# Gated linear attention: a unit's two rows in the two halves of the TensorE array, output bias added by GpSimd

## The edit

The weighted values of row 0 go to PSUM partitions 0 to 63 and those of row 1 to partitions 64 to 127, over the same 128 columns; before, both went to partitions 0 to 63, side by side in columns. ScalarE copies them as 128 x 128 and no longer as 64 x 256. Wo stands twice in SBUF, once in each half of the partitions, and the output projection of each row uses its own half of the array's rows, with its own PSUM bank for the result. The 65th row with the bias goes away. Instead, GpSimd adds bo (spread over all partitions) to the unit's rows of x, after the unit has been normalized and before the residual.

```diff
--- before.py
+++ after.py
@@ -97,7 +97,8 @@
 
         w_qkg = sb("g_w_qkg", [P, 3, DC, KV])
         w_v = sb("g_w_v", [P, DC, KV])
-        w_o = sb("g_w_o", [KV + 1, D])
+        w_o = sb("g_w_o", [P, D])
+        b_o = sb("g_b_o", [P, D])
         b_qkg = sb("g_b_qkg", [P, 3])
         b_v = sb("g_b_v", [P, 2, KV])
         level_mask = sb("g_level_mask", [P, NEAR_W + P])
@@ -120,14 +121,14 @@
         AL = sb("g_AL", [P, 2, 2, NEAR_W + P])
         near = sb("g_near", [P, 2, 2, 32])
         v = sb("g_v", [P, 2, 2, KV])
-        oT = sb("g_oT", [KV + 1, 2, 2, P])
+        oT = sb("g_oT", [P, 2, P])
 
         psT = ps("g_psT", [P, 512])
         psP = ps("g_psP", [P, 512])
         psV = ps("g_psV", [P, 512])
         psL = ps("g_psL", [P, 2, 512])
         psO = ps("g_psO", [P, 512])
-        psW = ps("g_psW", [P, 512])
+        psW = ps("g_psW", [P, 2, 512])
 
         x_dma = [sem("g_x_even"), sem("g_x_odd")]
         w_dma = sem("g_w_dma")
@@ -163,6 +164,7 @@
         oT_done = sem("g_oT_done")
         W_ps = sem("g_W_ps")
         x1_done = sem("g_x1_done")
+        bo_done = sem("g_bo_done")
 
         def load_consts(sp):
             sp.dma_start(ident[:], hbm["ident"]).then_inc(ident_dma, 16)
@@ -171,13 +173,14 @@
                 (w_qkg[:, 2], hbm["L0_attn_Wg"]), (w_v[:], hbm["L0_attn_Wv"]),
             ):
                 sp.dma_start(dst, src.rearrange("(c p) n -> p c n", p=P)).then_inc(w_dma, 16)
-            sp.dma_start(w_o[0:KV, :], hbm["L0_attn_Wo"]).then_inc(w_dma, 16)
-            sp.dma_start(w_o[KV:KV + 1, :], hbm["L0_attn_bo"].rearrange("(a n) -> a n", a=1)).then_inc(w_dma, 16)
+            for r in range(2):
+                sp.dma_start(w_o[r * KV:(r + 1) * KV, :], hbm["L0_attn_Wo"]).then_inc(w_dma, 16)
+            sp.dma_start(b_o[:], hbm["L0_attn_bo"].partition_broadcast(P)).then_inc(w_dma, 16)
             sp.dma_start(b_qkg[:], hbm["attn_bias_cols"]).then_inc(w_dma, 16)
             for r in range(2):
                 sp.dma_start(b_v[:, r, :], hbm["L0_attn_bv"].partition_broadcast(P)).then_inc(w_dma, 16)
             sp.dma_start(level_mask[:], hbm["level_mask"]).then_inc(w_dma, 16)
-        NW = 10 * 16
+        NW = 11 * 16
 
         block = ctx.enter_context(nc.Block())
 
@@ -235,11 +238,21 @@
                         eng.wait_ge(product_done, u * 5 + k + 1)
                         E = E2
 
+            def bias_of(u):
+
+                eng.wait_ge(hn_done, u + 1)
+                rows = x_all[:, bass.ds(u * 2, 2), :]
+                eng.tensor_tensor(rows, rows, b_o[:].unsqueeze(1).broadcast_to([P, 2, D]), ALU.add).then_inc(bo_done, 1)
+
             def body(i, parity, on):
+                if isinstance(i, int) and i == 0:
+                    eng.wait_ge(w_dma, NW)
                 if on(2):
                     rstd_of(i + 2, parity)
                 if on(1):
                     blocks_of(i + 1, 1 - parity)
+                if on(0):
+                    bias_of(i)
             run_skewed(eng, units, LEAD, TAIL, body, DRAIN)
 
         @block.scalar
@@ -285,7 +298,7 @@
             def outputs_of(u, parity):
                 eng.wait_ge(O_ps, u + 1)
                 need(eng, W_ps, u - 1)
-                eng.activation(oT[0:KV, parity], psO[0:KV, 0:2 * P].rearrange("p (b t) -> p b t", b=2), ACT.Copy).then_inc(oT_done, 1)
+                eng.activation(oT[:, parity], psO[:, 0:P], ACT.Copy).then_inc(oT_done, 1)
 
             def body(i, parity, on):
                 other = 1 - parity
@@ -311,8 +324,7 @@
                 last = eng.memset(fac[h][:], 1.0)
                 if h in (8, 32):
                     last.then_inc(setup_v, 1)
-            eng.memset(psL[:], 0.0)
-            eng.memset(oT[KV:KV + 1], 1.0).then_inc(setup_v, 1)
+            eng.memset(psL[:], 0.0).then_inc(setup_v, 1)
 
             def v_of(u, parity):
                 eng.wait_ge(v_ps, u + 1)
@@ -371,7 +383,8 @@
 
             def residual_of(u):
                 eng.wait_ge(W_ps, u + 1)
-                eng.tensor_tensor(x_all[:, bass.ds(u * 2, 2), :], psW[:].rearrange("p (b d) -> p b d", b=2),
+                eng.wait_ge(bo_done, u + 1)
+                eng.tensor_tensor(x_all[:, bass.ds(u * 2, 2), :], psW[:, :, 0:D],
                                   x_all[:, bass.ds(u * 2, 2), :], ALU.add).then_inc(x1_done, 1)
 
             def body(i, parity, on):
@@ -466,14 +479,14 @@
                 eng.wait_ge(v_done, u + 1)
                 need(eng, oT_done, u)
                 for r in range(2):
-                    last = eng.matmul(psO[0:KV, r * P:(r + 1) * P], v[:, parity, r, :], AL[:, parity, r, NEAR_W:NEAR_W + P], start=True, stop=True)
+                    last = eng.matmul(psO[r * KV:(r + 1) * KV, 0:P], v[:, parity, r, :], AL[:, parity, r, NEAR_W:NEAR_W + P], start=True, stop=True)
                 last.then_inc(O_ps, 1)
 
             def project_out(u, parity):
                 eng.wait_ge(oT_done, u + 1)
                 need(eng, x1_done, u)
                 for r in range(2):
-                    last = eng.matmul(psW[:, r * D:(r + 1) * D], oT[:, parity, r, :], w_o[:], start=True, stop=True)
+                    last = eng.matmul(psW[:, r, 0:D], oT[r * KV:(r + 1) * KV, parity, :], w_o[r * KV:(r + 1) * KV, :], start=True, stop=True)
                 last.then_inc(W_ps, 1)
 
             def body(i, parity, on):
```

## What the kernel has to compute

```python
x = x + _L0_attn_ref(_layernorm(x, axis=-1), ...)      # the block that is changed
x = x + _L0_xattn_ref(_layernorm(x, axis=-1), ctx_1024, ctx_1024, ...)
x = x + _L0_ffn_ref(_layernorm(x, axis=-1), ...)

def _gla_forward(hidden_state, Wq, bq, Wk, bk, Wv, bv, Wg, bg, Wo, bo):   # K = V = 64
    q = hidden_state @ Wq + bq
    k = jax.nn.sigmoid(hidden_state @ Wk + bk)
    g = jax.nn.sigmoid(hidden_state @ Wg + bg)
    v = hidden_state @ Wv + bv
    def step(state, inp):
        q_t, k_t, g_t, v_t = inp
        state = state * g_t[:, :, None] + k_t[:, :, None] * v_t[:, None, :]
        out_t = jnp.einsum('bkv,bk->bv', state, q_t)
        return (state, out_t)
    ...
    out = out @ Wo + bo
    return (out, final_state)
```

## The kernel as it stood

| | before |
|---|---|
| median of 3 runs | 1707.56 us |
| profiled execution, its own time | 1707.64 us |
| its span in the profile | 1705.8 us |
| TensorE busy (matmul), whole span | 1577.3 us, 92% |
| VectorE busy | 1357.0 us, 80% |
| ScalarE busy | 1227.1 us, 72% |
| GpSimd busy | 841.5 us, 49% |
| 200 to 300 us, in the first stage: TensorE, VectorE, ScalarE, GpSimd busy | 99.51, 92.98, 64.86, 66.88 us |
| granted TensorE clock, 200 to 300 us | 1.00 |

### Profiler output for the unedited kernel

How to read it: one execution, slowest core, us unless ns; L and a number is a source line. 1 busy time by engine, 2 the same in 40 slices (tenths; PEclk the granted TensorE clock), 3 DMA queues, 4 the chain that set the end, 5 groups by cost and what they waited for, 6 DMA issues and landing times. The chain is left out here.

```text
span 1705.8 us, 73728 instructions
## 1 busy us (share of the span) xinstructions
PE 1577.3 (92%) x27840; PEld 1262.0 (74%) x27840; DVE 1357.0 (80%) x2918; ACT 1227.1 (72%) x2753; POOL 841.5 (49%) x1742
## 2 busy tenths in 40 slices
PE   6999999997999999999999999999999957899997
PEld 5888888885677777777777777777777745778886
DVE  5999999993798888888888888888888876555553
ACT  3666666663888888888888888888888863566664
POOL 4666666661455555555555555555555544111111
PEclk9999999997999999999999999999999987899999
DMA  4540000000011111101111011110111024121221
GB/s 145 163 137 0 0 0 0 0 0 20 20 34 32 37 37 37 35 27 37 37 37 37 25 37 37 37 37 25 37 37 42 31 71 148 52 83 61 85 82 63
DMA packets 71422, 79.47 MB, mean 47 GB/s; under 512 B 8033, under 2 KB 61602, under 8 KB 71330
## 3 DMA queue, kind: packets, MB, share of 16 engines
q1 hardware_dynamic: 69794, 74.05, 14.2%
q0 software_dynamic: 1536, 4.10, 0.7%
HBM read 42.34 MB, written 35.92 MB: 46 GB/s over the span
## 5 line engine op out<-in xcount | busy, mean ns | idle before, releaser
L1054 DVE TENSOR_REDUCE a_nmax<-a_psM 128x8 bf16<-128x1024 f32 x256 | 311.9, 1218 | 105.0 <-PE a_psM L1219 103.7
L877 POOL TENSOR_TENSOR a_parts<-a_parts 128x512 f32<-128x512 f32 x128 | 162.4, 1269 | 240.6 <-ACT a_parts L991 240.6
L981 ACT ACTIVATE a_pT<-a_psE 128x1024 f32<-128x1024 f32 x256 | 252.3, 1060 | 6.8 <-PE a_psE L1248 6.8
L991 ACT ACTIVATE a_parts<-a_psO,a_half_rows 128x256 f32<-128x256 f32 x512 | 202.3, 494 | 71.2 <-DVE a_oT L1070 71.2
L1061 DVE RECIPROCAL a_rden<-a_parts 128x256 f32<-128x256 f32 x128 | 223.5, 1746 | 14.1 <-POOL a_parts L877 10.5
L1272 PE MATMUL a_psA<-a_w_o,a_oT 128*128 128x256 f32 x512 | 144.7, 405 | 29.2 <-DVE x_rows L1076 26.6
L341 DVE TENSOR_TENSOR g_X<-g_X,g_fac 128x256 f32<-128x256 f32 (+1 forms) x384 | 153.7, 400 | 0.8
L1240 PE MATMUL a_psE<-lent_q,a_kT 32*128 32x256 f32 x2048 | 147.1, 400 | 4.3 <-issue 0.9
L1262 PE MATMUL a_psO<-a_pT,a_v 128*32 128x128 f32 x4096 | 139.2, 277 | 7.5 <-ACT a_pT L981 5.6
L1272 PEld LDWEIGHTS a_psA<-a_w_o,a_oT 128*128 128x128 f32 x512 | 87.2, 190 | 65.3 <-issue 47.2
L1204 PE MATMUL a_psE<-lent_w,a_cT 128*128 128x256 f32 x512 | 130.2, 398 | 1.6
(11 more groups left out here) (227 smaller groups left out, 3691.6 us busy)
## 6 DMA issues: line engine op xcount, KB each, us to landing
x_rows<-in_x SPq DMA_DIRECT2D x64, 256.0 KB, 2.9
a_cT<-in_ctx_turned SPq DMA_DIRECT2D x64, 256.0 KB, 2.7
out_x<-x_rows SPq DMA_DIRECT2D x16, 1024.0 KB, 4.9
x_early<-x_rows SPq DMA_DIRECT2D x48, 260.0 KB, 3.0
x_late<-x_rows SPq DMA_DIRECT2D x16, 260.0 KB, 3.4
f_w<-in_L_ffn_w SPq DMA_DIRECT2D x2, 1024.0 KB, 11.3
f_work<-scratch_idx SPq DMA_DIRECT2D x1, 512.0 KB, 6.1
lent_w<-in_L_xattn_Wq SPq DMA_DIRECT2D x1, 256.0 KB, 3.2
```

Of the source, the lines that this page charges most:

```text
L877: eng.tensor_tensor(parts[:, 0], parts[:, 0], parts[:, 1], ALU.add).then_inc(joined, 1)
L981: eng.activation(pT[:, r, 2 * pair:2 * pair + 2], psE[:, 2 * pair:2 * pair + 2].rearrange("p q (k t) -> p q k t", k=4), ACT.Exp).then_inc( ...
L991: last = eng.activation(parts[:, odd, what], psO[:, odd * 2 * P:(odd + 1) * 2 * P], ACT.Copy, scale=half_rows[:, half:half + 1])
L1054: eng.tensor_reduce(out, psM[:].rearrange("p q (k s) -> p q k s", k=4), AX.X, ALU.max, negate=True).then_inc(nmax_done, 1)
```

## Timing with the edit

Slower: a run takes 1.0% more time than it did.

The changed kernel took 1727.66 us (median of 5 runs, 1725.59 to 1730.63), against 1707.56 us before: a ratio of 1.0105, 95% interval 1.0083 to 1.0126. It is slower by about 20 us, about 1% and clear of the noise. The profiled execution took 1727.66 us with a span of 1725.6 us.

What follows compares the result with a forecast made beforehand. The prediction took a TensorE-VectorE loop (output projection, residual, last level, next level products) to set the pace, with VectorE the next limit: 1707.6 - 8.6 (projection wait) + 2 (GpSimd lateness) = 1701 us, range 1689 to 1714 us.

Steps and rivals of the forecast that it cites:

- what bounds the stage: Linear-attention stage: VectorE is the next limit, waiting 0.13 us per unit for the projection, so at most 8.6 us gained.
- the halves overlap: Output projection on TensorE: two projections on different row halves overlap, saving an estimated 0.2 to 0.4 us of 1.13 us.
- the cost of the addition: GpSimd: the 1.27 us addition fits into 1.72 us idle per unit; sometimes delays the next norm scale, costing 2 us.
- The rival sentence: Addition delays GpSimd's norm scales and block factors, or slows VectorE on shared memory, 0.2 us per unit: 1720 us; chance 0.14.
- the idle time that "stays": VectorE ahead of the statistics: 8.6 us of idle time in 35 units has no releaser and remains after the change.

## Afterwards

### Why the prediction was wrong

The forecast was 1701 us, a small gain: TensorE's output projection shrinks, VectorE waits 0.13 us less in each of the 64 units (8.6 us in all), and GpSimd's new addition fits into its idle time at a cost of 2 us. The kernel took 1727.66 us.

**The main cause.** GpSimd's new 128x512 addition (1273 ns) runs at the same time as VectorE's level 0 product (the first of a unit's six level products, 128x256), whose two inputs are both in SBUF, and that product finishes only when the addition is over. In all 34 cases between 150 and 350 us it took 1.12 to 1.39 us and ended 0.28 to 0.29 us behind the addition; in that stretch of the first stage, the mean of the five 128x256 levels rose from 416 to 581 ns, which is 5 x 0.165 = 0.83 us in each unit, all of it on the engine that was nearly the limit already. VectorE was then busy for 200.00 of 200 us. With the addition alone put into the kernel before, the time rose to 1736 us (ratio to the kernel before 1.0126); with the addition alone taken out of the changed kernel, which leaves the bias out of the result, it fell to 1699 us (ratio 0.9918); with a fill of 1165 ns in its place, which writes SBUF but reads none, it was 1700 us and the levels took 417 ns. So the cause is shown, by presence, absence and kind of access.

The Trainium skill has this rule: SBUF — State Buffer, section "Who interferes with whom", says that a VectorE instruction with two SBUF inputs contends with a GpSimd instruction that reads SBUF and not with one that only writes it. The Trainium skill's same page, section "Summary: rules for kernel authors", says that of two such instructions the second one to issue is blocked until the first has finished. The runs agree on all three points: 1.12 us and more beside the addition, 0.41 us beside the fill, and level 0, which starts behind the addition, ends only 0.28 us after it.

**Right: what bounds the stage.** The forecast said that VectorE is the next limit behind the loop of output projection and residual addition, with at most 8.6 us to gain. With the halves alone, without GpSimd's addition, the profile's span fell from 1705.8 to 1697.7 us, by 8.1 us, and the residual addition no longer waited for the projection (4.7 us in 200 us before, 0.0 in that run). The medians of the timed runs differ by more, 12.7 us (1711.67 against 1699.01 us; by the interval of the ratio 9 to 19 us), so 8.6 us as an upper bound may be somewhat low.

**Right: the halves overlap.** The matmuls of the output projection took 0.70 us in place of 1.13 us; the 0.43 us saved lie just above the estimated 0.2 to 0.4 us. The forecast did not count that the product of v with the pair matrix, which now goes to two halves of the partitions, shrinks as well, from 0.65 to 0.44 us. Most of this could not be used, as VectorE stands behind it.

**Wrong: the cost of the addition.** The forecast compared the addition's 1.27 us with GpSimd's 1.72 us of idle time per unit, called it a fit, and took 2 us off the gain for lateness. The comparison of time was sound: with the fill in the addition's place, GpSimd was busy for 179.67 us of 200, longer than in the changed kernel (169.76), and nothing was lost. The failing step was to price the addition by GpSimd's idle time alone, at 2 us, without asking what VectorE does in the same microsecond. Its price was about 28 us: the span is 1697.7 us without it and 1725.6 us with it. Put into the kernel before, it cost 24 us (1711.67 against 1736.11 us). The direct neighbour in order of time was level 0, which reads both its inputs from SBUF. The rival sentence did name a slowing of VectorE on shared memory, at 0.2 us per unit beyond the gain, which gives 1720 us; being slower by over 1% was given a chance of 0.14. That is the right mechanism at too small a size: the levels lost 0.83 us a unit, and the stage 0.30 us net.

The trace of the kernel before already had such a hold-up, in the other direction, with GpSimd as the one that waits. VectorE and GpSimd lines of it (start us, us):

```profile
290.02 0.42 DVE L341 TENSOR_TENSOR g_X<-g_X,g_fac 128x256 f32<-128x256 f32 x1
290.04 0.57 POOL L233 TENSOR_SCALAR g_fac<-g_X 128x128 f32<-128x128 f32 x1
...
295.83 0.31 POOL L233 TENSOR_SCALAR g_fac<-g_X 128x128 f32<-128x128 f32 x1
```

The same GpSimd instruction (L233, 128x128) takes 0.56 to 0.57 us in the 18 units between 150 and 350 us where VectorE's product with two SBUF inputs has started 0.01 to 0.03 us ahead of it, and then ends 0.16 to 0.18 us behind that product. In the 17 others, where the residual addition with its one input from PSUM runs beside it, it takes 0.30 to 0.31 us. In these rows the instruction that starts first keeps its time and the other one waits.

**Wrong: the idle time that "stays".** The 8.6 us of idle time ahead of VectorE's layer norm statistics, in 200 us, were taken as fixed. They remained in the run with the halves alone (9.1 us) and with the fill (8.4 us), but were 0.0 in both kernels in which the addition holds level 0 up. So part of the hold-up is given back. Per unit: 0.83 us lost, and (4.7 + 8.6) / 35 = 0.38 us of idle time gone, 0.45 us net. The stage shows 0.30 us: from VectorE's first reduction (one in each unit) to its last, 63 units later, it took 363.8 us before and 382.8 us after. Of the 0.15 us between, about 0.05 us is in VectorE's other instructions, which are shorter (level 5 alone fell from 319 to 276 ns), and about 0.06 us in instructions that overlap more: the durations of a unit add up to 0.94 us more than VectorE's busy time before, and to 1.00 us more after. The rest is not traced. These 19.0 us are nearly all of the 19.8 us by which the span grew.

**Open.** Moving GpSimd's addition beside VectorE's one-input reduction, with VectorE's levels 4 and 5, residual addition and gated query reordered, took most of the hold-up away (449 ns a level), and cost 2 us by the medians, 6 us by the profiled spans, against the same order without it. But that order cost the time by itself (1719.78 us without any addition). Whether a place exists in which the halves' gain stays whole was not found.

### What to carry to other kernels

Work put on GpSimd is not free because GpSimd is idle: look at which VectorE instruction runs at that moment, and count the full overlap as lost if GpSimd's instruction reads SBUF and VectorE's takes both inputs from SBUF. In these runs VectorE's instructions with one SBUF input, alone or beside one from PSUM, were not held up: the statistics kept their 0.75 us, the reduction about 0.81 us and the residual addition 0.67 to 0.69 us beside the addition. Before a term moves from a matmul (here the bias, as a 65th row of a matmul that runs in any case) to an elementwise engine, compare the price of it there with what the matmul gains, which the next engine's limit may cap.

### What the runs showed of the hardware that was not expected

- The hold-up is of whole instructions: a product of 0.42 us took 1.12 to 1.39 us, and ended 0.28 to 0.29 us after the 1.27 us addition did, in 34 of 34 cases.
- It goes both ways: in the kernel before, a GpSimd instruction of 0.31 us took 0.57 us when it started 0.02 us behind such a product.
- A GpSimd fill of 1165 ns beside the same product left it at 0.41 us.
- VectorE's gap of 0.5 us in every second unit ("issue", 8.4 to 9.1 us in 200 us, and 6.7 to 7.8 us in the reordered kernels) vanished in both kernels in which level 0 was held up by the addition. Why was not tried.
- Reordering four short VectorE instructions (level 4, residual addition, gated query, level 5) with no work added moved the kernel from 1699 to 1720 us, more than the halves gain.
